# Five of sixteen key/value preparation tiles moved into a state-space loop, with the spread of C through one PSUM bank in two halves

## The chip, the cores and the metric

The kernel runs on one NeuronCore of a Trainium2 chip. The metric is the device time of one execution in microseconds. The engines are named as the profile names them: PE (TensorE, matmul), PEld (its weight load), DVE (VectorE), ACT (ScalarE), POOL (GpSimd) and SP (SyncE, which here issues nearly all DMAs). PSUM, the accumulator memory that PE writes, has eight banks of 128 x 512 fp32.

## The reference

The program computes a model of two layers on x (64 sequences of 32 steps, 128 wide) with a context of 257 rows for each sequence. Its order is

```python
x = x + cross_attention_0(layernorm(x), ctx)
x = x + state_space(layernorm(x))
x = x + ffn_0(layernorm(x))          # quantised weights and activations, depthwise convolution
x = x + cross_attention_1(layernorm(x), ctx, mask)
x = x + recurrent_attention(layernorm(x))
x = x + routed_ffn(layernorm(x))     # one of eight experts
```

Two parts matter here. The state-space layer computes, for 16 states n of each of 128 channels, along time,

```python
h = exp(A[:, n] * dt) * h + dt * B[n] * x     # a scan over time
y = y + h * C[n]
```

The second cross-attention needs, for each sequence, keys `ctx @ w_k + b_k` and values `ctx @ w_v`. They depend on the context and on weights alone, so they can be computed at any time before that layer.

## The kernel before

The stages run one after the other (functions `a_*` to `f_*`, one for each engine). Every engine has its own list of instructions, written out by hand, and executes it in order; semaphores (`wait_ge`, `then_inc`) tie the lists together. The order in a list is thus the order in which these functions issue, and nothing else rearranges it.

**The state-space loop** (stage B) has 32 turns, q = 0 to 31: 16 states for each of two halves of the 2048 columns, 1024 columns at a time. In a turn
- PE spreads row B of the state over all partitions into two banks (`spread_B`, L638, two bf16 matmuls of 512 columns), which are double buffered (banks 0 to 3), and row C into banks 4 and 5 (`spread_C`, L638 too), which are one buffer of two banks;
- ACT computes the decay `exp(A dt)` for turn q + 3 (`decay`, L699) into one of four buffers, and copies C from PSUM to SBUF (`out_of_psum`, L707), into one of four buffers;
- DVE multiplies B by dt x in PSUM (`drive`, L752), and scans (L769) into one of two buffers;
- POOL multiplies the scan's result by C (L600) into one of four buffers;
- PE adds that product into banks 6 and 7 by an identity matmul (`summed`, L632, two fp32 matmuls of 512 columns).

**The key and value tiles.** There are 16 tiles of four sequences. A tile is loaded by SP (L514, two buffers), and is worked off in five units: three key units (L550, one fp32 matmul of 344 columns; ACT adds the bias and copies, L570) and two value units (L546, four fp32 matmuls of 128 columns; ACT copies, L567). Units take banks 5 and 7 in turn. SP then writes the tile to a scratch tensor in HBM (L525 and L527, five DMAs), and the staging buffer of tile t is used again by tile t + 2, whose first ACT copy waits for these writes. The load of tile t + 2 waits until PE has read tile t. The first two loads wait for the writes of the mask (L510), since they share a buffer.

In the kernel before, all 16 tiles lie in stage C, the first feed-forward layer: four at its start (`K_FIRST = 4`), one after each of the four groups of quantised activations, and eight between the 16 matmuls L935 of the first product. In that middle part DVE takes each product out of PSUM (L875), ACT makes the middle tap of the convolution (L995), DVE the two others (L863), and ACT the silu (L987). When the fourth silu is done, PE goes on with L945.

Of the kernel before, what the change touches and what calls it, by code (L numbers as in the profile page):

```python
# [17 lines left out]
ACT = mybir.ActivationFunctionType  # L18
# [6 lines left out]
P = 128  # L25
B, S, D = 64, 32, 128
T = B * S
NT = T // P
CH = 512
# [90 lines left out]
def build_program(nc, x_d, ctxl_d, ctxlT_d, ctxT_d, mask_d, w_d, v_d, r_d, c_d, we_d, out_d):  # L120
    with ExitStack() as ctx:
# [13 lines left out]
        def banks(i, n):  # L135
            return psum[:, i * CH:(i + n) * CH]
# [329 lines left out]
        HT = T // 2  # L466
        b_a = [t[:, i * HT:(i + 1) * HT] for t in b_a for i in range(2)]
        b_u = [banks(0, 2), banks(2, 2)]
        b_C, b_Y = banks(4, 2), banks(6, 2)
        LAST = 2 * NSTATE - 1  # L470
        b_h = [rb_.take(HT) for _ in range(2)]
        b_hc = [rb_.take(HT) for _ in range(4)]
# [57 lines left out]
            sp.dma_start(vlast_d.rearrange("b c d -> b (c d)"), k_vl.rearrange("p c d -> p (c d)"))\  # L530
              .then_inc(sem("k_out"), 16)

        K_FIRST = 4
        k_bank = (bank[5], bank[7])

        def keys_pe(pe, tiles):
            for t in tiles:
                pe.wait_ge(sem(f"in{t % 2}"), X_IN + 16 * (t // 2 + 1))
                for u in range(5):
                    i = 5 * t + u  # L540
                    if i >= 2:
                        pe.wait_ge(sem("k_s"), i - 1)
                    if u >= 3:
                        for k in range(4):
                            at = ((u - 3) * 2 + k // 2) * K2P + k % 2 * P
                            ins = pe.matmul(k_bank[i % 2][:, k * P:(k + 1) * P], k_ctx[t % 2][:, at:at + P], w("xv"),  # L546
                                            start=True, stop=True)
                        ins.then_inc(sem("k_p"), 1)
                        continue
                    pe.matmul(k_bank[i % 2][:, 0:KU], w("xk"), k_ctx[t % 2][:, u * KU:(u + 1) * KU],  # L550
                              start=True, stop=True).then_inc(sem("k_p"), 1)

        def last_values_pe(pe):
            pe.wait_ge(sem("once_load"), 2 * 16)
# [1 line left out]
            pe.matmul(k_bank[0][0:B, 0:D], k_lT, w("xv"), start=True, stop=True).then_inc(sem("k_p"), 1)  # L556
            pe.wait_ge(sem("k_s"), K_UNITS + 4)

        def keys_act(act, tiles):
            for t in tiles:  # L560
                for u in range(5):
                    i = 5 * t + u
                    act.wait_ge(sem("k_p"), i + 1)
                    if u == 0 and t >= 2:
                        act.wait_ge(sem(f"k_w{t % 2}"), 5 * 16 * (t // 2))
                    if u >= 3:
                        act.activation(k_vs[t % 2][:, (u - 3) * CH:(u - 2) * CH], k_bank[i % 2], ACT.Copy)\  # L567
                           .then_inc(sem("k_s"), 1)
                        continue
                    act.activation(k_st[t % 2][:, u * KU:(u + 1) * KU], k_bank[i % 2][:, 0:KU], ACT.Identity,  # L570
                                   bias=vec("xbk")).then_inc(sem("k_s"), 1)

        def last_values_act(act):
            act.wait_ge(sem("k_p"), K_UNITS + 1)
# [5 lines left out]
        def b_pool(pool):  # L580
            ln_pool(pool, 1)

            pool.wait_ge(sem("ln_xn"), 2 * NC)
            pool.wait_ge(sem("ln_T"), 2 * NC)
            pool.tensor_tensor(xn_tok[:, :, :], xn_tok[:, :, :],
                               row("bout").unsqueeze(1).broadcast_to([P, NT, D]), ALU.add)\
                .then_inc(sem("b_res"), 1)
            pool.tensor_tensor(x_tok[:, :, :], x_tok[:, :, :],
                               row("beta").unsqueeze(1).broadcast_to([P, NT, D]), ALU.add)\
                .then_inc(sem("b_res"), 1)  # L590
            pool.wait_ge(sem("once_load"), 2 * 16)
            pool.memset(k_vl, 0.0).then_inc(sem("k_m"), 1)
            pool.memset(k_mf[:, :, K2], 0.0).then_inc(sem("k_m"), 1)
            pool.tensor_copy(k_mf[:, :, 0:K2], k_mask[:, :, 0:K2]).then_inc(sem("k_m"), 1)
            for q in range(2 * NSTATE):
                pool.wait_ge(sem("b_c"), q + 1)
                pool.wait_ge(sem("b_scan"), q + 1)
                if q >= 4:
                    pool.wait_ge(sem("b_yadd"), q - 3)
                pool.tensor_tensor(b_hc[q % 4], b_c[q % 4], b_h[q % 2], ALU.mult).then_inc(sem("b_hc"), 1)  # L600
            ln_pool(pool, 2)

        def b_pe(pe):
# [29 lines left out]
                                    start=(n == 0), stop=(n == NSTATE - 1), skip_group_check=True)  # L633
                ins.then_inc(sem("b_yadd"), 1)

            def spread(out, row_, hf):
                for c in range(2):
                    ins = pe.matmul(out[:, c * CH:(c + 1) * CH], b_sel[:, row_:row_ + 1].broadcast_to([P, P]),  # L638
                                    b_part[:, hf * HT + c * CH:hf * HT + (c + 1) * CH], start=True, stop=True)
                return ins  # L640

            def spread_B(q):
                if q >= 2:
                    pe.wait_ge(sem("b_scan"), q - 1)
                spread(b_u[q % 2], q % NSTATE, q // NSTATE).then_inc(sem("b_B"), 1)

            def spread_C(q):
                if q >= 1:
                    pe.wait_ge(sem("b_c"), q)
                spread(b_C, NSTATE + q % NSTATE, q // NSTATE).then_inc(sem("b_C"), 1)  # L650

            spread_B(0)
            spread_C(0)
            for q in range(LAST + 1):
                if q < LAST:
                    spread_B(q + 1)
                    spread_C(q + 1)
                if q >= 2:
                    summed(q - 2)
            summed(LAST - 1)  # L660
            summed(LAST)
            pe.wait_ge(sem("b_scan"), LAST + 1)
# [8 lines left out]
        def b_act(act):  # L671
# [29 lines left out]
                               scale=b_aneg[:, n:n + 1]).then_inc(sem("b_a"), 1)  # L701

            def out_of_psum(q):
                act.wait_ge(sem("b_C"), q + 1)
                if q >= 4:
                    act.wait_ge(sem("b_hc"), q - 3)
                act.activation(b_c[q % 4], b_C, ACT.Copy).then_inc(sem("b_c"), 1)  # L707

            for q in range(4):
                decay(q)  # L710
# [1 line left out]
            out_of_psum(0)  # L712
            for q in range(1, 2 * NSTATE):
                out_of_psum(q)
                if q + 3 < 2 * NSTATE:
                    decay(q + 3)

# [188 lines left out]

        def c_pe(pe):
            pe.wait_ge(sem("b_yz"), 2)
            keys_pe(pe, range(K_FIRST))
            pe.wait_ge(sem("dve_once"), ONCE["c_wsum"])  # L910
            pe.matmul(bank[0][:, 0:2], c_ones, c_wsum, start=True, stop=True).then_inc(sem("pe_once"), 1)
            pe.wait_ge(sem("dve_once"), ONCE["c_identb"])
            for c in range(NC):
                pe.wait_ge(sem("c_scale"), c + 1)
                if c >= 1:
                    pe.wait_ge(sem("c_R"), c)
                    pe.wait_ge(sem("c_qT"), c)
                for t in range(4):
                    ins = pe.matmul(bank[4][:, t * P:(t + 1) * P],
                                    c_dq[:, 4 * c + t:4 * c + t + 1].broadcast_to([P, P]), ident,  # L920
                                    start=True, stop=True)
                ins.then_inc(sem("c_Rp"), 1)
                pe.wait_ge(sem("c_q"), c + 1)
                for t in range(4):
                    ins = pe.transpose(bank[6][:, t * 64:(t + 1) * 64].bitcast(BF16), c_q[:, 4 * c + t, :],
                                       c_identb)
                ins.then_inc(sem("c_qt"), 1)
                keys_pe(pe, [K_FIRST + c])
            pe.wait_ge(sem("c_wq"), 2)
            for k in range(16):  # L930
                j, c = k // 4, k % 4
                pe.wait_ge(sem("c_qT"), c + 1)
                if k >= 4:
                    pe.wait_ge(sem("c_hp"), k - 3)
                pe.matmul(bank[k % 4], c_w1q[:, j * P:(j + 1) * P], c_qT[:, c * CH:(c + 1) * CH],  # L935
                          start=True, stop=True).then_inc(sem("c_h"), 1)
                if k % 2:
                    keys_pe(pe, [K_FIRST + NC + k // 2])
            last_values_pe(pe)
            pe.wait_ge(sem("c_hp"), 16)  # L940
            pe.wait_ge(sem("c_hs"), 4)
# [31 lines left out]
            down(NT - 1)  # L973

        def c_act(act):
            keys_act(act, range(K_FIRST))
            for c in range(NC):
                act.wait_ge(sem("c_Rp"), c + 1)
                act.activation(c_R[:, c * CH:(c + 1) * CH], bank[4], ACT.Copy).then_inc(sem("c_R"), 1)
                act.wait_ge(sem("c_qt"), c + 1)  # L980
                act.activation(c_qT[:, c * CH:(c + 1) * CH], bank[6][:, 0:CH // 2].bitcast(BF16), ACT.Copy)\
                   .then_inc(sem("c_qT"), 1)
                keys_act(act, [K_FIRST + c])

            def silu(j):
                act.wait_ge(sem("c_side"), 2 * j + 2)
                act.activation(c_hs[j], c_t[j % 2], ACT.Silu).then_inc(sem("c_hs"), 1)  # L987

            for j in range(4):
                keys_act(act, [K_FIRST + NC + 2 * j])  # L990
                if j >= 2:
                    silu(j - 2)
                    act.wait_ge(sem("c_hs"), j - 1)
                act.wait_ge(sem("c_hp"), 4 * j + 4)
                act.activation(steps(c_t[j % 2]), c_hp[j % 2][:, :, 1:S + 1], ACT.Identity,  # L995
                               scale=vec("convw", 3 * j + 1), bias=vec("convb", j)).then_inc(sem("c_mid"), 1)
                keys_act(act, [K_FIRST + NC + 2 * j + 1])
            last_values_act(act)
            silu(2)
            silu(3)  # L1000
# [1017 lines left out]
```

## Time and profile before

| | |
|---|---|
| median of 3 runs | 1038.5 us (1033.53 to 1039.49) |
| profiled execution | 1042.19 us, of which the span of the records is 1040.3 us |
| PE busy | 766.3 us (74%) |
| DVE busy | 647.4 us (62%) |
| ACT busy | 474.8 us (46%) |
| POOL busy | 405.2 us (39%) |
| granted PE clock, mean | 0.871 |
| state-space loop, first to last scan start | 116.0 to 226.8 us |
| stage C, from the first key unit to L945 | 238.15 to 357.19 us |

Shares over the whole span mix six stages with different limits. How to read the rows further down: a timeline row gives the start in us from the start of the span, the duration in us, the engine, the line of the kernel, the instruction, what it writes and reads with shapes, how many instructions the row merges (x), and in brackets how long the engine was idle before it and which instruction released it. An fp32 matmul shows as two records, a bf16 matmul as one. A record of PE includes the time until its last value is written, so consecutive records overlap.

### The profile page before, as it was taken

The numbers are of one execution on the slowest core, as the hardware profiler recorded it, in microseconds if no ns is written. First come the engines' busy times: TensorE is split into PE (matmuls) and PEld (weight loads), VectorE is DVE, ScalarE is ACT, GpSimd is POOL, SyncE is SP. The second block draws the span as 40 slices with busy tenths as digits, with TensorE's granted clock in tenths as the row PEclk, the third lists the DMA queues.
The fourth block names the chain that finished last, engine by engine and source line by source line (L and its number), as shares of the span: only waits on it lengthen the run. The fifth ranks groups of instructions, "written<-read, shape, count | busy, mean of one in ns | idle before, by whom it ended". The sixth has DMA issues, their size and how long they took to land.

```text
span 1040.3 us, 17371 instructions
## 1 busy us (share of the span) xinstructions
PE 766.3 (74%) x5978; PEld 470.5 (45%) x5987; DVE 647.4 (62%) x1361; ACT 474.8 (46%) x1049; POOL 405.2 (39%) x476
## 2 busy tenths in 40 slices
PE   4986477778476565999999998479998665606885
PEld 2653132236364462555555554313332464505775
DVE  4345999988815676677777776624345898722332
ACT  3656765534256563666766766023325131301111
POOL 3006366661100004888888887100000232154553
PEclk9998699999798776999999999689888757657998
DMA  9624930005388600333333332000003000017872
GB/s 262 245 76 123 235 112 1 0 1 180 120 249 244 193 16 1 87 107 114 107 107 107 107 107 77 1 0 10 11 10 86 28 2 3 1 69 255 271 256 87
DMA packets 64758, 105.76 MB, mean 102 GB/s; under 512 B 7914, under 2 KB 47980, under 8 KB 64448
## 3 DMA queue, kind: packets, MB, share of 16 engines
q1 hardware_dynamic: 59888, 83.79, 27.6%
q0 software_dynamic: 4816, 21.26, 5.9%
q8 instruction: 33, 0.54, 0.2%
q14 instruction: 21, 0.17, 0.1%
HBM read 72.35 MB, written 33.14 MB: 101 GB/s over the span
## 4 chain that ended last, share of the span: by engine, by line
PE 27%; DVE 14%; issue 13%; POOL 13%; DMA 6%; ACT 4%; POOLq 1%; SPq 1%; DVEq 0%; ACTq 0%
PE psum L1438 7%; POOL arena L1107 6%; POOL arena L1099 4%; PE psum L1796 3%; DMA arena<-sorted 3%; PE psum L546 3%; DVE arena L1663 2%; PE psum L1458 2%; DMA keys<-ring 2%; PE psum L550 2%; DVE ln_st L210 2%; PE psum L1806 1%; POOL sorted L1745 1%; DVE arena L1669 1%; PE psum L1499 1%
## 5 line engine op out<-in xcount | busy, mean ns | idle before, releaser
L1239 ACT ACTIVATE arena<-psum,arena 128x257 f32<-128x257 f32 x256 | 119.1, 471 | 69.7 <-DVE arena L1273 69.7
L1107 POOL TENSOR_TENSOR arena<-arena 128x512 f32<-128x512 f32 x128 | 133.1, 1040 | 41.2 <-DVE arena L1280 41.2
L227 POOL TENSOR_TENSOR ln_rstd<-ln_var,neg_half 128x4 f32<-128x4 f32 x32 | 32.5, 1015 | 259.2 <-DVE ln_var L215 259.2
L600 POOL TENSOR_TENSOR arena<-arena 128x1024 f32<-128x1024 f32 x32 | 75.4, 2358 | 55.8 <-DVE arena L769 35.2
L1273 DVE TENSOR_REDUCE arena<-psum 128x2 f32<-128x514 f32 x128 | 87.9, 688 | 13.6 <-PE psum L1148 13.0
L1158 PE MATMUL psum<-constants,arena 128*128 128x128 f32 x512 | 85.0, 289 | 15.5 <-POOL arena L1107 13.3
L1148 PE MATMUL psum<-ring,arena 64*128 64x257 f32 x512 | 91.5, 435 | 4.2 <-POOL arena L1099 2.7
L1425 POOL TENSOR_TENSOR arena<-arena 128x1024 f32<-128x1024 f32 (+3 forms) x16 | 19.3, 1208 | 182.7 <-DVE arena L1669 182.7
L1158 PEld LDWEIGHTS psum<-constants,arena 128*128 128x128 f32 x512 | 54.5, 142 | 64.3 <-POOL arena L1107 45.0
L769 DVE TENSOR_TENSOR_SCAN arena<-arena,psum 128x1024 f32<-128x1024 f32 x32 | 73.2, 2286 | 2.8
L1438 PE MATMUL psum<-ring,weights 128*128 128x512 f32 (+2 forms) x128 | 69.1, 672 | 7.1 <-ACT ring L1578 5.4
L632 PE MATMUL psum<-arena,constants 128*128 128x512 f32 x128 | 60.3, 594 | 4.4 <-POOL arena L600 3.0
L638 PE MATMUL psum<-arena 128*128 128x512 bf16 x123 | 35.2, 408 | 38.4 <-DVE arena L769 20.5
L1825 ACT ACTIVATE arena<-psum 128x512 f32<-128x512 f32 x23 | 13.7, 597 | 104.4 <-PE psum L1796 104.4
L1099 POOL TENSOR_TENSOR arena<-constants,arena 128x128 f32<-128x128 f32 x128 | 56.3, 461 | 3.0 <-ACT arena L1233 3.0
L699 ACT ACTIVATE arena<-arena 128x992 f32<-128x992 f32 x32 | 35.6, 1120 | 41.3 <-DVE arena L769 35.9
L550 PE MATMUL psum<-ring,weights 128*128 128x344 f32 x96 | 37.7, 503 | 20.3 <-ACT ring L570 20.1
L1629 DVE SCALAR_TENSOR_TENSOR ring<-psum,vectors,ring 128x512 f32<-128x512 f32 x20 | 15.0, 750 | 59.1 <-PE psum L1458 57.7
L1148 PEld LDWEIGHTS psum<-ring,arena 64*128 64x128 f32 x512 | 39.3, 187 | 27.4 <-issue 21.5
L1280 DVE RECIPROCAL arena<-arena 128x2 f32<-128x2 f32 x128 | 20.3, 159 | 50.0 <-ACT arena L1239 50.0
L238 PE MATMUL psum<-constants,xn_tok 128*128 128x128 f32 x80 | 20.4, 424 | 41.3 <-DVE xn_tok L220 41.2
L1239 ACT ACTIVATION_READ_ACCUMULATOR arena<-psum,arena 128x1 f32 x256 | 50.2, 196 | 0.0
(289 smaller groups left out, 1722.8 us busy)
## 6 DMA issues: line engine op xcount, KB each, us to landing
ring<-keys SPq DMA_DIRECT2D x64, 386.0 KB, 3.0
arena<-in_ctxT SPq DMA_DIRECT2D x16, 516.0 KB, 4.4
keys<-ring SPq DMA_DIRECT2D x16, 516.0 KB, 9.9
ring<-in_ctxT SPq DMA_DIRECT2D x16, 516.0 KB, 4.1
keys<-ring SPq DMA_DIRECT2D x64, 129.0 KB, 3.8
keys<-ring SPq DMA_DIRECT2D x8, 512.0 KB, 4.9
keys<-v_tok SPq DMA_DIRECT2D x8, 512.0 KB, 4.9
sorted<-blank SPq DMA_DIRECT2D x1, 2967.0 KB, 11.6
```

The costliest lines, as they stand in the source:

```text
L550: pe.matmul(k_bank[i % 2][:, 0:KU], w("xk"), k_ctx[t % 2][:, u * KU:(u + 1) * KU], start=True, stop=True).then_inc(sem("k_p"), 1)
L600: pool.tensor_tensor(b_hc[q % 4], b_c[q % 4], b_h[q % 2], ALU.mult).then_inc(sem("b_hc"), 1)
L632: ins = pe.matmul(b_Y[:, c * CH:(c + 1) * CH], ident, b_hc[q % 4][:, c * CH:(c + 1) * CH], start=(n == 0), stop=(n == NSTATE - 1), skip_gr ...
L699: act.activation(steps(b_a[q % 4])[:, :, 1:S], steps(b_dt[:, hf * HT:(hf + 1) * HT])[:, :, 1:S], ACT.Exp, scale=b_aneg[:, n:n + 1]).then_i ...
L769: dve.tensor_tensor_scan(b_h[q % 2], b_a[q % 4], b_u[q % 2], 0.0, ALU.mult, ALU.add)\
L1099: ins = pool.tensor_tensor(d_qb[j % 2][:, h * P:(h + 1) * P].rearrange("p (h s) -> p h s", s=S), const(sel).rearrange("p (h s) -> p h s", ...
L1107: pool.tensor_tensor(d_p[j % 2][:, cs, 0:KB * P], d_p[j % 2][:, cs, 0:KB * P], d_rs[j % 2][:, cs].unsqueeze(2).broadcast_to([P, 2, KB * P] ...
L1148: ins = pe.matmul(bank[2 * half + i][:, 0:K2], d_qb[j % 2][rows, half * P:(half + 1) * P], d_keys[j % 4][rows, half * K2P:half * K2P + K2] ...
L1158: ins = pe.transpose(bank[4 + half][:, (c * KB + k) * P:(c * KB + k + 1) * P], d_p[j % 2][:, 2 * half + c, k * P:(k + 1) * P], ident)
L1239: ins = act.activation(d_p[j % 2][:, c, 0:K2], bank[c][:, 0:K2], ACT.Exp, bias=d_nmax[j % 2][:, c:c + 1], accum_out=d_sum[j % 2][:, c:c + 1])
L1273: dve.tensor_reduce(d_nmax[j % 2][:, cs], banks(2 * half, 2).rearrange("p (c k) -> p c k", c=2)[:, :, 0:K2], AX.X, ALU.max, negate=True).t ...
L1438: ins = pe.matmul(bank[2 + o[0] % 6][0:m, :], lhsT, rhs, start=True, stop=True)
```

## The change

Five tiles, that is 25 units, move from stage C into the state-space loop: turn q of PE's loop, for q = 6 to 30, ends with unit q - 6, and turn q of ACT's loop, for q = 7 to 31, has that of unit q - 7 between the copy of C and the decay. All of these units use bank 5. So that this bank is free, C no longer has two banks, but one (bank 4), through which its two halves pass one after the other: half 1 is spread when ACT has copied half 0. `K_FIRST` goes from 4 to 2, and the tiles between the 16 matmuls of the first product from 8 to 5.

```diff
-        b_C, b_Y = banks(4, 2), banks(6, 2)
+        b_C, b_Y = bank[4], banks(6, 2)
...
-        K_FIRST = 4
+        K_EARLY, K_FROM, K_FIRST, K_MID = 25, 6, 2, 5
         k_bank = (bank[5], bank[7])
...
+        def k_into(i):
+            return k_bank[0] if i < K_EARLY else k_bank[i % 2]
+
+        def keys_pe(pe, units):
+            for i in units:
+                t, u = divmod(i, 5)
+                if u == 0:
+                    pe.wait_ge(sem(f"in{t % 2}"), X_IN + 16 * (t // 2 + 1))
+                if i >= 1:
+                    pe.wait_ge(sem("k_s"), i if i <= K_EARLY else i - 1)
...
-                pool.wait_ge(sem("b_c"), q + 1)
+                pool.wait_ge(sem("b_c"), 2 * q + 2)
...
-            def spread_C(q):
-                if q >= 1:
-                    pe.wait_ge(sem("b_c"), q)
-                spread(b_C, NSTATE + q % NSTATE, q // NSTATE).then_inc(sem("b_C"), 1)
-
+            def spread_C(q, c):
+                if q or c:
+                    pe.wait_ge(sem("b_c"), 2 * q + c)
+                spread(b_C, NSTATE + q % NSTATE, q // NSTATE, c).then_inc(sem("b_C"), 1)
+
+            spread_C(0, 0)
             spread_B(0)
-            spread_C(0)
+            spread_C(0, 1)
             for q in range(LAST + 1):
                 if q < LAST:
+                    spread_C(q + 1, 0)
                     spread_B(q + 1)
-                    spread_C(q + 1)
+                    spread_C(q + 1, 1)
                 if q >= 2:
                     summed(q - 2)
+                if 0 <= q - K_FROM < K_EARLY:
+                    keys_pe(pe, [q - K_FROM])
...
             def out_of_psum(q):
-                act.wait_ge(sem("b_C"), q + 1)
-                if q >= 4:
-                    act.wait_ge(sem("b_hc"), q - 3)
-                act.activation(b_c[q % 4], b_C, ACT.Copy).then_inc(sem("b_c"), 1)
+                for c in range(2):
+                    act.wait_ge(sem("b_C"), 2 * q + c + 1)
+                    if q >= 4:
+                        act.wait_ge(sem("b_hc"), q - 3)
+                    act.activation(b_c[q % 4][:, c * CH:(c + 1) * CH], b_C, ACT.Copy).then_inc(sem("b_c"), 1)
...
                 out_of_psum(q)
+                if 0 <= q - 1 - K_FROM < K_EARLY:
+                    keys_act(act, [q - 1 - K_FROM])
                 if q + 3 < 2 * NSTATE:
                     decay(q + 3)
...
-            keys_pe(pe, range(K_FIRST))
+            for t in range(K_FIRST):
+                keys_pe(pe, k_units(K_EARLY // 5 + t))
...
-                if k % 2:
-                    keys_pe(pe, [K_FIRST + NC + k // 2])
+                if k % 3 == 1:
+                    keys_pe(pe, k_units(NT - K_MID + k // 3))
...
             for j in range(4):
-                keys_act(act, [K_FIRST + NC + 2 * j])
+                keys_act(act, k_units(NT - K_MID + (0, 1, 3, 4)[j]))
...
-                keys_act(act, [K_FIRST + NC + 2 * j + 1])
+                if j == 1:
+                    keys_act(act, k_units(NT - K_MID + 2))
```

PE's list in two turns of the state-space loop, before (L638 spreads B and C, L632 is the identity matmul):

```order
L638 MATMUL psum<-arena 128x512 [waits b_scan]
L638 MATMUL psum<-arena 128x512
L638 MATMUL psum<-arena 128x512 [waits b_c]
L638 MATMUL psum<-arena 128x512
L632 MATMUL psum<-arena,constants 128x512 [waits b_hc]
L632 MATMUL psum<-arena,constants 128x512
```

and the same turn in the changed program, from q = 7 on (L642 spreads, L637 is the identity matmul, L556 a key unit):

```order
L642 MATMUL psum<-arena 128x512 [waits b_c]
L642 MATMUL psum<-arena 128x512 [waits b_scan]
L642 MATMUL psum<-arena 128x512
L642 MATMUL psum<-arena 128x512 [waits b_c]
L637 MATMUL psum<-arena,constants 128x512 [waits b_hc]
L637 MATMUL psum<-arena,constants 128x512
L556 MATMUL psum<-ring,weights 128x344 [waits k_s]
```

The first L642 is half 0 of C, the next two are B, the fourth is half 1 of C, which now stands behind a wait for ACT's copy of half 0, with the identity matmuls, the unit and the next turn's B queued behind it.

ACT's list in the same loop, before (L707 copies C, L699 is the decay):

```order
L707 ACTIVATE arena<-psum 128x1024 [waits b_C]
L699 ACTIVATE arena<-arena 128x32x31 [waits b_scan]
```

and in the changed program (L717 copies a half of C, L575 a key unit, L708 is the decay):

```order
L717 ACTIVATE arena<-psum 128x512 [waits b_hc,b_C] x2
L575 ACTIVATE ring<-psum,vectors 128x344 [waits k_p]
L708 ACTIVATE arena<-arena 128x32x31 [waits b_scan]
L717 ACTIVATE arena<-psum 128x512 [waits b_hc,b_C] x2
```

The copy of the unit, which waits for PE, stands ahead of the decay and of the next turn's half 0 of C.

## Rows read from the trace of the kernel before

**Rows 1.** Timeline, one turn of the loop; columns as described above.

```profile
204.53 1.21 DVE L752 TENSOR_TENSOR psum<-psum,arena 128x1024 f32<-128x1024 f32 x1
204.65 1.12 ACT L699 ACTIVATE arena<-arena 128x992 f32<-128x992 f32 x1 [1.38 <-DVE arena L769]
204.67 1.04 PE L638 MATMUL psum<-arena 128*128 128x512 bf16 x4 [0.75 <-DVE arena L769]
204.75 2.37 POOL L600 TENSOR_TENSOR arena<-arena 128x1024 f32<-128x1024 f32 x1 [1.13 <-DVE arena L769]
205.54 1.88 PE L632 MATMUL psum<-arena,constants 128*128 128x512 f32 x4
205.83 2.29 DVE L769 TENSOR_TENSOR_SCAN arena<-arena,psum 128x1024 f32<-128x1024 f32 x1
```

**Rows 2.** Busy time by stretch (loop, then stage C); the number behind POOL is PE's clock.

```profile
190.00:205.00 15.00, 11.35 (x34) 4.50 (x35) 14.64 (x10) 8.84 (x9) 9.70 (x5) 1.00 0.00 0
296.00:311.00 15.00, 10.24 (x51) 7.85 (x51) 2.58 (x4) 7.55 (x12) 0.00 (x0) 0.89 0.83 253
311.00:327.00 16.00, 12.27 (x70) 8.85 (x70) 8.48 (x8) 9.98 (x16) 0.00 (x0) 1.00 0.89 267
```

**Rows 3.** Timeline, start of the loop.

```profile
114.67 4.16 ACT L699 ACTIVATE arena<-arena 128x992 f32<-128x992 f32 x4 [5.35 <-DVE arena L745]
118.22 1.21 DVE L752 TENSOR_TENSOR psum<-psum,arena 128x1024 f32<-128x1024 f32 x1
118.74 1.00 ACT L707 ACTIVATE arena<-psum 128x1024 f32<-128x1024 f32 x1
119.80 1.89 PE L638 MATMUL psum<-arena 128*128 128x512 bf16 x4 [6.92 <-ACT arena L707]
```

**Rows 4.** Scans: all (duration min/median/max in ns, first and last start), and turn 5.

```profile
L769 DVE TENSOR_TENSOR_SCAN arena<-arena,psum x32: 2274/2287/2289, 116.0 to 226.8; 128x1024 f32<-128x1024 f32 x32
...
133.55 2.29 DVE L769 TENSOR_TENSOR_SCAN arena<-arena,psum 128x1024 f32<-128x1024 f32 x1
```

**Rows 5.** Context loads: SP's issue of the first two, and time to landing.

```profile
139.32 0.84 SPq L514 DMA_DIRECT2D ring<-in_ctxT  x2
...
DMA to landing us min/median/max: 3.4/4.1/5.7
```

**Rows 6.** Timeline, units of tiles in stage C.

```profile
288.00 0.98 ACT L570 ACTIVATE ring<-psum,vectors 128x344 f32<-128x344 f32 x2 [0.45 <-DMA keys<-ring]
289.28 1.96 PE L546 MATMUL psum<-weights,ring 128*128 128x128 f32 x16
290.37 0.60 ACT L567 ACTIVATE ring<-psum 128x512 f32<-128x512 f32 x1 [0.34 <-PE psum L546]
339.17 2.22 PE L550 MATMUL psum<-ring,weights 128*128 128x344 f32 x6
339.95 1.12 ACT L570 ACTIVATE ring<-psum,vectors 128x344 f32<-128x344 f32 x2 [0.42 <-PE psum L550]
```

**Rows 7.** Timeline, start of stage C on DVE.

```profile
258.79 0.16 DVE L838 TENSOR_SCALAR arena<-psum 128x2 f32<-128x2 f32 x1 [3.07 <-PE psum L911]
```

**Rows 8.** Timeline, middle part of stage C: first eviction, third L935, then L945.

```profile
296.64 1.29 DVE L875 TENSOR_TENSOR arena<-psum,arena 128x512 f32<-128x512 f32 x2 [13.73 <-remote]
303.96 0.63 PE L935 MATMUL psum<-arena 128*128 128x512 bf16 x1
357.19 1.08 PE L945 MATMUL psum<-constants,arena 128*128 128x128 f32 x4 [4.33 <-ACT arena L987]
```

**Rows 9.** Groups from 296.3 to 357.1: busy us, mean ns, idle before.

```profile
L863 DVE SCALAR_TENSOR_TENSOR arena<-arena,vectors 128x2048 f32<-128x2048 f32 x8 | 18.7, 2348 | 0.4
L570 ACT ACTIVATE ring<-psum,vectors 128x344 f32<-128x344 f32 x24 | 12.4, 541 | 9.2 <-PE psum L550 5.2 <-DMA keys<-ring 3.9
L995 ACT ACTIVATE arena<-arena,vectors 128x2048 f32<-128x2048 f32 x4 | 8.4, 2096 | 2.2 <-DVE arena L875 2.1
L987 ACT ACTIVATE arena<-arena 128x2048 f32<-128x2048 f32 x4 | 7.5, 1910 | 0.0
```

More of the change, by code:

```diff
@@ L531, in b_sp, with k_units @@
               .then_inc(sem("k_out"), 16)
-        K_FIRST = 4
+        K_EARLY, K_FROM, K_FIRST, K_MID = 25, 6, 2, 5
         k_bank = (bank[5], bank[7])
[L536 to L551, printed above, removed]
+        def k_units(t):
+            return range(5 * t, 5 * t + 5)
+        def k_into(i):
[7 more added lines that the diff above has]
+                    pe.wait_ge(sem("k_s"), i if i <= K_EARLY else i - 1)
+                if u >= 3:
+                    for k in range(4):
+                        at = ((u - 3) * 2 + k // 2) * K2P + k % 2 * P
+                        ins = pe.matmul(k_into(i)[:, k * P:(k + 1) * P], k_ctx[t % 2][:, at:at + P], w("xv"),
+                                        start=True, stop=True)
+                    ins.then_inc(sem("k_p"), 1)
+                    continue
+                pe.matmul(k_into(i)[:, 0:KU], w("xk"), k_ctx[t % 2][:, u * KU:(u + 1) * KU],
+                          start=True, stop=True).then_inc(sem("k_p"), 1)
         def last_values_pe(pe):
@@ L557, in last_values_pe, with keys_act @@
             pe.wait_ge(sem("k_s"), K_UNITS + 4)
[L559 to L571, printed above, removed]
+        def keys_act(act, units):
+            for i in units:
+                t, u = divmod(i, 5)
+                act.wait_ge(sem("k_p"), i + 1)
+                if u == 0 and t >= 2:
+                    act.wait_ge(sem(f"k_w{t % 2}"), 5 * 16 * (t // 2))
+                if u >= 3:
+                    act.activation(k_vs[t % 2][:, (u - 3) * CH:(u - 2) * CH], k_into(i), ACT.Copy)\
+                       .then_inc(sem("k_s"), 1)
+                    continue
+                act.activation(k_st[t % 2][:, u * KU:(u + 1) * KU], k_into(i)[:, 0:KU], ACT.Identity,
+                               bias=vec("xbk")).then_inc(sem("k_s"), 1)
         def last_values_act(act):
@@ L634, in summed, with spread @@
                 ins.then_inc(sem("b_yadd"), 1)
[L636 to L640, printed above, removed]
+            def spread(out, row_, hf, c):
+                return pe.matmul(out, b_sel[:, row_:row_ + 1].broadcast_to([P, P]),
+                                 b_part[:, hf * HT + c * CH:hf * HT + (c + 1) * CH], start=True, stop=True)
             def spread_B(q):
@@ L644, in spread_B @@
                     pe.wait_ge(sem("b_scan"), q - 1)
-                spread(b_u[q % 2], q % NSTATE, q // NSTATE).then_inc(sem("b_B"), 1)
-            def spread_C(q):
-                if q >= 1:
-                    pe.wait_ge(sem("b_c"), q)
-                spread(b_C, NSTATE + q % NSTATE, q // NSTATE).then_inc(sem("b_C"), 1)
+                for c in range(2):
+                    ins = spread(b_u[q % 2][:, c * CH:(c + 1) * CH], q % NSTATE, q // NSTATE, c)
+                ins.then_inc(sem("b_B"), 1)
+            def spread_C(q, c):
[3 more added lines that the diff above has]
+            spread_C(0, 0)
             spread_B(0)
-            spread_C(0)
+            spread_C(0, 1)
             for q in range(LAST + 1):
                 if q < LAST:
+                    spread_C(q + 1, 0)
                     spread_B(q + 1)
-                    spread_C(q + 1)
+                    spread_C(q + 1, 1)
                 if q >= 2:
                     summed(q - 2)
+                if 0 <= q - K_FROM < K_EARLY:
+                    keys_pe(pe, [q - K_FROM])
             summed(LAST - 1)
@@ L703, in out_of_psum @@
             def out_of_psum(q):
-                act.wait_ge(sem("b_C"), q + 1)
-                if q >= 4:
-                    act.wait_ge(sem("b_hc"), q - 3)
-                act.activation(b_c[q % 4], b_C, ACT.Copy).then_inc(sem("b_c"), 1)
+                for c in range(2):
+                    act.wait_ge(sem("b_C"), 2 * q + c + 1)
+                    if q >= 4:
+                        act.wait_ge(sem("b_hc"), q - 3)
+                    act.activation(b_c[q % 4][:, c * CH:(c + 1) * CH], b_C, ACT.Copy).then_inc(sem("b_c"), 1)
             for q in range(4):
@@ L927, in c_pe @@
                 ins.then_inc(sem("c_qt"), 1)
-                keys_pe(pe, [K_FIRST + c])
+                keys_pe(pe, k_units(K_EARLY // 5 + K_FIRST + c))
             pe.wait_ge(sem("c_wq"), 2)
@@ L975, in c_act @@
         def c_act(act):
-            keys_act(act, range(K_FIRST))
+            for t in range(K_FIRST):
+                keys_act(act, k_units(K_EARLY // 5 + t))
             for c in range(NC):
@@ L982, in c_act @@
                    .then_inc(sem("c_qT"), 1)
-                keys_act(act, [K_FIRST + c])
+                keys_act(act, k_units(K_EARLY // 5 + K_FIRST + c))
             def silu(j):
```

## The prediction

> **What bounds the kernel now.** I read three views: the timeline of one turn of the state-space loop, the busy time by stretch, and the timeline and groups of stage C, where the moved tiles lie today. In the loop the reader is to see that DVE never rests: the product starts at 204.53, the scan at 205.83, and 1.21 + 2.29 us make a turn of 3.50 us [rows 1]. DVE is busy 14.64 of 15 us [rows 2]. The others have room: in a turn ACT works about 2.1 us (decay 1.12, copy of C 1.00 [rows 1, 3]), POOL 2.37, and PE from 204.67 to 207.42, about 2.6 us of issue. In stage C the reader is to see DVE waiting: 3.07 us for a small matmul that stands behind the first four tiles [rows 7], and in the middle part 60.55 us from the first eviction to L945 [rows 8], while DVE has there only 8 x 2.35 us of convolution and 16 evictions of about 0.65. So room in the loop, and work in the way in stage C. What decides is not the room but what a turn now waits for.
>
> **The new ring of waits in the loop.** Follow half 1 of C on PE. Behind it stand the identity matmuls of the turn, then the unit. ACT's next work is the copy of that unit, then the decay, then half 0 of the next C. And PE's next half 1 of C waits for just that copy. Every step waits for the one before, on one engine or across, and it is one turn long, so a turn can't be shorter than this ring. Its steps:
> - half 1 of C: 0.22 us. Four such matmuls stand ahead of L632 for 0.87 us (204.67 to 205.54) [rows 1].
> - identity matmuls: four records, 1.71 us to the next issue, 0.43 each (1.88 less the 0.17 or so of the last one's way out) [rows 1].
> - unit, from its first matmul to the start of ACT's copy: a key unit 0.78 (339.17 to 339.95), a little more with a wait ahead of it, so 0.83; a value unit 1.09 (289.28 to 290.37) [rows 6].
> - ACT's copy of the unit, to the start of the next instruction: 0.98 for two, less 0.55 for the last, is 0.43, say 0.44; the value copy 0.60, so 0.50 [rows 6].
> - decay: (4.16 - 1.12) / 3 = 1.02 us [rows 1, 3].
> - half 0 of C, 512 columns, until done: 0.60, as the value copy of the same shape [rows 6]. PE starts about 0.06 us after such a copy ends (118.74 + 1.00 to 119.80) [rows 3].
>
> The sum is 4.88 us with a key unit and 5.20 us with a value unit, against DVE's 3.50. Bounds for it: the lower takes 0.78 for the unit and finds another 0.2 us in waits that overlap, 4.6 and 4.9; the upper gives each of the two crossings 0.1 us more and the clock a few short drops, 5.1 and 5.5. I take the sum, since all of its terms are rows of the same shapes.
>
> **How much of it lands on the end.** The ring begins with unit 0 and the lead of the other engines is short: B is spread behind the unit, so DVE's next product waits for it at the second turn after. Four decay buffers don't help, as the late one is B.
> - Start of the loop. C's two halves now need ACT before B of turn 1 may follow, and ACT first does four decays, to 118.83 [rows 3]. Then, at the clock that PE has there (four bf16 matmuls in 1.89 us against 1.04 later [rows 1, 3]): copy to 119.34, half 1 to 120.0, copy to 120.6, half 0 of turn 1, and B of turn 1 ready at 122.1. The product of turn 1 stood at 118.22 [rows 3]. Cost 3.9 us; with the full clock 2.7.
> - Scan 5 then ends at 133.55 + 2.29 + 3.9 = 139.7 [rows 4]. The decay, the copy of half 0 (1.8 us in all), half 1 and the identity matmuls follow, and unit 0 is due at 143.5. Its tile lands at 139.32 + 4.1 = 143.4 [rows 5], just in time; at the slowest landing, 5.7, it is 1.6 late.
> - From unit 0 the copies, the decay and half 0 take 3.0 us: half 1 of turn 7's ring at 146.5. From there 22 turns bring it to PE's turn 29: 14 key units and 8 value units (units 1 to 22), 14 x 4.88 + 8 x 5.20 = 109.9, so 256.4. Identity matmuls, unit 23, half 0 and B of turn 31 with their way out add 3.6; the product and the last scan 1.3 + 2.29: the loop ends at 263.6. Before it ended at 226.8 + 2.3 = 229.1 [rows 4]. **The loop costs 34.5 us.** In it the 2.5 us that DVE spends between the two halves of the columns vanish, as DVE then waits anyway.
>
> The 25 units' own PE time (0.57 or 0.98 each) and the second copy of C (0.60 + 0.50 against 1.00) are in the ring. The moved tiles' DMAs, one load and five writes each on SP's queue, lie beside a loop in which the DMA share is 0.00 [rows 2]; a tile has five turns, some 25 us. If that cover went, they would hold up a unit by the time of a landing, 4.1 us.
>
> **What stage C gives back.**
> - Its start: two tiles instead of four ahead of L911, so DVE's wait of 3.07 us goes [rows 7]; what is late next is DVE itself, whose chain runs on to the first group. 3.0 us. The four groups with one tile each stay as they are.
> - Its middle: five tiles instead of eight. Counted from the first eviction (296.64): the first tile, whose copies wait for writes as now, frees PE at 7.3 (303.96) [rows 8]. Evictions to 9.3, middle tap 2.1 to 11.4, second tile 3.9 to 15.3 (estimated from its five units [rows 6]), evictions to 16.9, tap to 19.0, third tile to 22.9, fourth right behind it to 27.4, table load (1.28 in the trace) and silu 1.9 to 30.6, tap to 32.7, fifth tile to 38.5 (after PE has stood idle, at the lower clock), silu to 40.4. DVE meanwhile evicts to 39.4 and does the last two convolutions, 4.7 each, to 49.0; the last silu ends at 50.9, L945 at 51.1 [rows 9]. Against 60.55: 9.4 us. Bounds: all three tiles' ACT time and waits gone, 3 x (22.6 + 19.3) / 8 = 15.7 (22.6 is the copies' busy time, 19.3 the idle time ahead of them, key and value copies together); or only half of my figure, 4.7, if the waits regroup.
>
> **Sum.** 34.5 - 3.0 - 9.4 = +22.1 us. On the profiled execution's 1042.2 us this gives 1064.3. That execution is 3.7 us above the median of the runs shown, 1038.5; from the median it is **1060.5 us, 2% slower**.
>
> **A rule against the change.** PE is busy 11.35 of 15 us in the loop at a clock of 1.00 [rows 2]; in the ring its work is 3.2 of about 5 us, with one gap of some 1.7 us in each turn. Rows speak both ways on such a duty: 10.24 of 15 us went with 0.89, 12.27 of 16 with 1.00 [rows 2]. At the lower level a ring would be about 2.5 us longer (0.22 + 1.71 + 0.57 doubled), 22 turns 55 us. The Trainium skill (TensorE: Matmul & The Clock Gate, section "A second HAM failure mode: psum-queue depth-cycling") says that bf16 matmuls of 512 columns that cycle through PSUM banks idle so often between groups that the clock swings between its two levels. By the trace before, the loop, which does cycle so, holds 1.00; no row has it with the longer gap.
>
> **The rivals.**
> - The loop keeps DVE's pace (chance 0.08). The four buffers of C and of decay and the two of B absorb the ring. For it: PE's 3.2 us and ACT's 2.7 us of a turn both fit into 3.50. Against it: no buffer stands between half 1 of one turn and the next. Then only the 3.9 us of the start are lost: 1038.5 + 3.9 - 12.4 = 1030.0, not slower. The point that decides is a ring of 4.0 us: 22 turns at 4.0 and the 12.4 us of gain cancel.
> - The clock falls to its lower level in the loop (0.10): if throughout, 1060.5 + 55 = 1115; in a quarter of the turns 1074.
> - The middle of stage C gives nothing (0.07), because its end is DVE's convolutions and the last silu: 1060.5 + 9.4 = 1070.
> - The forecast as worked out: 0.75.
>
> **Numbers.** The forecast is 1060.5. Below it: the ring's lower bound 0.28 x 22 = 6.2, the start at full clock 1.2, the middle 3 better: 1050. Above: the ring's upper bound 0.25 x 22 = 5.5, a late landing 1.6, the middle 4.7 less: 1072; a clock that falls in a quarter of the turns takes it to 1077. Range 1050 to 1077; outside are the first rival and a clock low throughout. One per cent, 10.4 us, is about what a measurement of this kernel tells from no change. Slower by more (above 1048.9): 0.92; within 1%: 0.05 and faster: 0.03, both from the first rival and from what I may have overlooked.
>
> **What the profile after would show.** The loop's last scan should start near 261, not 227; in turns 10 to 30 scans should stand about 5 us apart, DVE idle some 1.4 us ahead of each product, released by the spread of B on PE, whose half 1 of C is released by ACT's copy of half 0, and ACT's unit copy by PE. A distance of 3.5 would prove the ring wrong, one of 7 the clock. The first product pair should be 3 to 4 us later than now. In stage C, DVE shouldn't wait ahead of the scaling that follows L911, and first eviction to L945 should be near 51 us. The forecast is wrong if ACT's unit copy finds its unit long done, or if the decay is not in the way of half 0.

## The result, and the profile after

The changed kernel takes 1056.9 us in the median of 6 runs (1053.67 to 1064.48), the kernel before, run beside it and before it, 1035.2 us (1029.32 to 1039.49). The ratio is 1.0197, 95% interval 1.0158 to 1.0236: slower by 2.0%, clear of no change, about 20.4 us by the ratio and 21.7 us by the difference of the medians. Whether it is more than 2% the interval doesn't tell. The forecast was +22.1 us on 1038.5.

The scans of the changed kernel (durations in ns, first and last start), to be held against [rows 4]:

```profile
L781 DVE TENSOR_TENSOR_SCAN arena<-arena,psum x32: 2280/2286/2289, 118.6 to 262.0; 128x1024 f32<-128x1024 f32 x32
```

The first scan starts 2.6 us later than before, by what goes on ahead of the loop, which the change doesn't touch. From first to last scan start it is 143.4 us instead of 110.8, with each scan as long as before. One turn with a value unit, from the timeline (start, duration; in brackets the idle time and who ended it), against [rows 1]:

```profile
183.49 0.39 PE L642 MATMUL psum<-arena 128*128 128x512 bf16 x1 [1.49 <-ACT arena L717]
183.71 1.88 PE L637 MATMUL psum<-arena,constants 128*128 128x512 f32 x4
...
185.43 1.05 PE L552 MATMUL psum<-weights,ring 128*128 128x128 f32 x8
...
186.52 0.60 ACT L572 ACTIVATE v_tok<-psum 128x512 f32<-128x512 f32 x1 [2.01 <-PE psum L552]
187.01 1.11 ACT L708 ACTIVATE arena<-arena 128x992 f32<-128x992 f32 x1
187.17 1.23 DVE L764 TENSOR_TENSOR psum<-psum,arena 128x1024 f32<-128x1024 f32 x1 [1.52 <-PE psum L642]
188.03 0.59 ACT L717 ACTIVATE arena<-psum 128x512 f32<-128x512 f32 x1
...
188.67 0.39 PE L642 MATMUL psum<-arena 128*128 128x512 bf16 x1 [1.54 <-ACT arena L717]
```

This is the ring of the prediction in a row: half 1 of C, identity matmuls, unit, ACT's copy of the unit, decay, half 0, half 1 again. 183.49 to 188.67 is 5.18 us; its steps are 0.22, 1.72, 1.09, 0.49, 1.02 and 0.64. Who waited for whom from 146 to 262 us (total, times, longest):

```profile
PE psum L642 <- ACT arena L717: 34.2, 24, 1.5
ACT ring L575 <- PE psum L556: 25.5, 15, 1.7
DVE psum L764 <- PE psum L642: 24.1, 19, 1.6
```

Every engine now waits in a turn of the ring, DVE too, which in a turn of before never did. And PE's clock (the number behind POOL) in a stretch of it:

```profile
182.00:218.00 36.00, 24.57 (x94) 12.55 (x94) 27.55 (x17) 19.48 (x29) 17.21 (x8) 1.00 0.16 47
```

In stage C the rows that answer to [rows 7, 8], all from the timeline; L850 is the scaling that stood at L838, L887 the eviction, L948 PE's product, L958 what L945 was:

```profile
291.31 0.16 DVE L850 TENSOR_SCALAR arena<-psum 128x2 f32<-128x2 f32 x1
...
330.97 1.29 DVE L887 TENSOR_TENSOR arena<-psum,arena 128x512 f32<-128x512 f32 x2 [15.53 <-PE psum L948]
...
332.82 0.98 ACT L575 ACTIVATE ring<-psum,vectors 128x344 f32<-128x344 f32 x2 [1.47 <-DMA keys<-v_tok]
...
335.90 0.81 PE L948 MATMUL psum<-arena 128*128 128x512 bf16 x3
...
379.38 3.01 PE L958 MATMUL psum<-constants,arena 128*128 128x128 f32 x13 [12.27 <-ACT arena L1001]
```

DVE no longer waits ahead of the scaling, and from the first eviction to L958 it is 48.4 us instead of 60.55.

The stretch that holds all that the change touches runs from the first scan to DVE's first reduction after L945. Each kernel has one such trace. I call it the stretch and use it below, since it leaves out what differs from run to run elsewhere. By pieces, in us:

| | before | changed | difference |
|---|---|---|---|
| first to last scan start | 110.8 | 143.4 | +32.6 |
| last scan to DVE's weight sums | 26.9 | 27.4 | +0.5 |
| weight sums to first group of activations | 17.8 | 14.7 | -3.1 |
| first group to first eviction | 25.15 | 26.96 | +1.8 |
| first eviction to first reduction | 61.7 | 49.5 | -12.1 |
| together | 242.3 | 261.9 | +19.6 |

### The profile page after: what moved, and what is told of

Its sections match the earlier page's. It is cut to its first block, busy times and chain, and to the rows that moved or that the text cites. A ratio compares the mean times of both kernels' runs of the same rounds, so it can differ in the third digit from the quotient of the medians.

```text
span 1056.9 us, 17439 instructions
## 1 busy us (share of the span) xinstructions
PE 765.6 (72%) x5987; PEld 468.2 (44%) x5987; DVE 649.2 (61%) x1361; ACT 476.3 (45%) x1081; POOL 405.1 (38%) x476
## 4 chain that ended last, share of the span: by engine, by line
PE 28%; DVE 16%; issue 13%; POOL 12%; ACT 4%; DMA 4%; POOLq 1%; SPq 0%; DVEq 0%; ACTq 0%
PE psum L1453 6%; POOL arena L1122 6%; POOL arena L1114 4%; PE psum L1811 3%; DMA arena<-sorted 3%; DVE arena L1678 2%; PE psum L637 2%; DVE ln_st L210 2%; PE psum L552 2%; PE psum L1473 2%; DVE xn_tok L220 1%; PE psum L1821 1%; POOL sorted L1760 1%; PE psum L556 1%; PE psum L1514 1%
## 5 line engine op out<-in xcount | busy, mean ns | idle before, releaser
L1254 ACT ACTIVATE arena<-psum,arena 128x257 f32<-128x257 f32 x256 | 119.1, 471 | 70.3 <-DVE arena L1288 70.3
L642 PE MATMUL psum<-arena 128*128 128x512 bf16 x128 | 41.8, 413 | 55.0 <-ACT arena L717 45.0
L1453 PE MATMUL psum<-ring,weights 128*128 128x512 f32 (+2 forms) x128 | 66.0, 645 | 7.1 <-ACT ring L1593 5.4
L637 PE MATMUL psum<-arena,constants 128*128 128x512 f32 x128 | 61.6, 607 | 0.0
L764 DVE TENSOR_TENSOR psum<-psum,arena 128x1024 f32<-128x1024 f32 x32 | 39.2, 1224 | 28.0 <-PE psum L642 27.9
L642 PEld LDWEIGHTS psum<-arena 128*128 128x128 bf16 x128 | 12.6, 101 | 86.4 <-ACT arena L717 63.8
L1811 PE MATMUL psum<-arena,ring 128*128 128x128 f32 x368 | 50.6, 295 | 0.0
```

The costliest lines, as they stand in the source:

```text
L637: ins = pe.matmul(b_Y[:, c * CH:(c + 1) * CH], ident, b_hc[q % 4][:, c * CH:(c + 1) * CH], start=(n == 0), stop=(n == NSTATE - 1), skip_gr ...
L642: return pe.matmul(out, b_sel[:, row_:row_ + 1].broadcast_to([P, P]), b_part[:, hf * HT + c * CH:hf * HT + (c + 1) * CH], start=True, stop ...
L1254: ins = act.activation(d_p[j % 2][:, c, 0:K2], bank[c][:, 0:K2], ACT.Exp, bias=d_nmax[j % 2][:, c:c + 1], accum_out=d_sum[j % 2][:, c:c + 1])
L1453: ins = pe.matmul(bank[2 + o[0] % 6][0:m, :], lhsT, rhs, start=True, stop=True)
L1811: ins = pe.matmul(bank[2 * half + b][:, k * P:(k + 1) * P], ring[:, slot, at:at + P], f_xe[b], start=True, stop=True)
```

## The experiments

Ratios are to the kernel before, run on the same chip, with 95% intervals. "Loop" is first to last scan start, "stretch" the whole of the table above, 242.3 us in the kernel before.

**C in halves, no unit in the loop.** `K_EARLY` is 0, the 16 tiles are in stage C in the places they had.

```diff
-        K_EARLY, K_FROM, K_FIRST, K_MID = 25, 6, 2, 5
+        K_EARLY, K_FROM, K_FIRST, K_MID = 0, 6, 4, 8
```

> C goes through one bank in two halves, but all sixteen tiles stay in stage C. The ring theory: without a unit nothing ties one turn to the next for longer than 3.50 us, so only the start of the loop is longer (second scan 7.5 us after the first instead of 3.5); first to last scan start 110.8 + 4.0 = 114.8 us, stage C as before, total 0.3 to 0.5% over before. Rival, the one bank itself slows every turn: scans over 3.5 us apart throughout, total nearer to the changed kernel.

Ratio 1.0043 (1.0008 to 1.0079). Loop 114.8 us: the second scan starts 7.49 us after the first, all others but one follow at 3.50. (The exception is the pause, in which DVE changes from one half of the columns to the other, 5.79 us as before.) The single bank costs 3.94 us at the start, and nothing in a turn without a unit. The other 28.6 us are due to the units.

**ACT copies the unit behind the decay.**

```diff
-                if 0 <= q - 1 - K_FROM < K_EARLY:
-                    keys_act(act, [q - 1 - K_FROM])
                 if q + 3 < 2 * NSTATE:
                     decay(q + 3)
+                if 0 <= q - 1 - K_FROM < K_EARLY:
+                    keys_act(act, [q - 1 - K_FROM])
```

> As the changed kernel, but on ACT the copy of the unit stands behind the decay, not ahead of it. Same work on every engine. The ring theory: the decay (1.02 us) leaves the ring, which is then 3.8 us with a key unit and 4.15 us with a value unit; first to last scan start falls from 143.4 us by 18 to 21 us to about 124, total about 1037. Rival, the loop is slow because of the work added to PE and ACT or its contention: no change, 143 us.

Ratio 0.9976 (0.9937 to 1.0014). Loop 122.6 us, turns of 3.81 to 3.86 and 4.13 to 4.17: just the 1.02 us of a decay less than 4.82 to 4.88 and 5.13 to 5.18, with the same work. The rival, that the added work as such makes the loop slow, falls.

**PE does the unit ahead of the identity matmuls.**

```diff
+                if 0 <= q - K_FROM < K_EARLY:
+                    keys_pe(pe, [q - K_FROM])
                 if q >= 2:
                     summed(q - 2)
-                if 0 <= q - K_FROM < K_EARLY:
-                    keys_pe(pe, [q - K_FROM])
```

> As the changed kernel, but on PE the unit stands ahead of the two identity matmuls, not behind them. Same work on every engine. The ring theory: the 1.72 us of the identity matmuls leave the ring, which is then 3.1 us (key unit) and 3.5 us (value unit), not over the 3.50 us of DVE: scans 3.5 us apart, first to last scan start about 115 us, total about 1029, below before by some 0.7%. Rival, the work added to PE and ACT or its contention: scans about 5 us apart as in the changed kernel, 143 us.

Ratio 0.9992 (0.9958 to 1.0025). Loop 119.1 us, 24 us less than the changed kernel by the order of two steps on PE. But where the ring has taken hold the turns are 3.59 and 3.90 us, not 3.50, and the ratio didn't fall to 0.993. The timeline of a turn shows a second ring:

```profile
166.20 0.39 PE L642 MATMUL psum<-arena 128*128 128x512 bf16 x1 [0.26 <-ACT arena L717]
166.43 0.74 PE L556 MATMUL psum<-ring,weights 128*128 128x344 f32 x2
...
167.01 1.88 PE L637 MATMUL psum<-arena,constants 128*128 128x512 f32 x4
...
168.72 0.81 PE L642 MATMUL psum<-arena 128*128 128x512 bf16 x3
169.14 0.60 ACT L717 ACTIVATE arena<-psum 128x512 f32<-128x512 f32 x1 [0.37 <-PE psum L642]
...
169.79 0.39 PE L642 MATMUL psum<-arena 128*128 128x512 bf16 x1 [0.26 <-ACT arena L717]
```

PE's list takes 2.52 us (166.20 to 168.72), then half 0 goes to ACT and back, 1.07 us, with only B beside it: 3.59.

**Three tiles in the loop.** `K_EARLY` 15, `K_FIRST` 4.

> Three tiles (15 units) in the loop instead of five; four at the start of stage C instead of two. The ring theory: ten turns fewer at 4.8 to 5.2 us instead of 3.5, so first to last scan start about 131 us (143.4 less 10 x 1.47, and a little back for DVE's pause between the halves of the columns); the 3.07 us ahead of the small matmul in stage C come back; total about 1048. Rival, a fixed price for having units in the loop at all: 143 us stay.

Ratio 1.0146 (1.0084 to 1.0207). Loop 132.1 us, 11.3 less for ten units fewer. In the ring the turns are 4.82 to 5.19 us, about 4.3 where it begins and ends, the rest 3.50, so there is no fixed price. The ratio is 0.5 points below the changed kernel's, where I had expected 0.9; the stretch, 253.7 us, is 8.2 us shorter, which would be 0.8.

**Start reordered** (on top of the early unit). ACT: decay 0, C of turn 0, decays 1 and 2. PE: B of turn 1 ahead of half 1 of C.

> The unit ahead of the identity matmuls as in the run before, and the start of the loop reordered: ACT copies C of turn 0 after its first decay instead of after four, and PE spreads B of turn 1 ahead of half 1 of C. If the later second scan is due to B of turn 1 standing behind two copies that stand behind four decays, second scan 3.5 us after the first, first to last scan start from 119.1 to about 115.5 us. Rival, it is PE's lower clock at that place: second scan stays 6 to 7.5 us after the first.

Ratio 1.000 (0.997 to 1.003). The second scan did come 3.52 us after the first, but the next turns took 4.73, 3.80 and 5.05, and the loop 119.2 us as before. The wait was moved by a few turns, not removed: my expectation of 115.5 us missed.

**Half 0 early** (on top of the last).

```diff
                     spread_C(q + 1, 1)
+                if 0 <= q - K_FROM < K_EARLY:
+                    keys_pe(pe, [q - K_FROM])
+                if q + 1 < LAST:
+                    spread_C(q + 2, 0)
                 if q >= 2:
                     summed(q - 2)
```

> As the run with the reordered start, and half 0 of the next C spread ahead of the identity matmuls as well. In the run with the early unit turns are 3.59 and 3.90 us. If these are PE's own list (0.22 + 0.57 or 0.89 + 1.72 us) plus the round trip of half 0 to ACT and back (1.07 us), which stood behind it, then the round trip goes beside the identity matmuls, turns are 3.50 us throughout, first to last scan start 112 to 113 us, total about 11 us below before (ratio 0.989). Rival, PE or ACT is at its limit there: 3.59 and 3.90 stay.

Ratio 0.9942 (0.9905 to 0.9978), where I had expected 0.989. From turn 8 on all turns are 3.50 us, but for the pause: with all 25 units in it, the loop runs at DVE's pace. Loop 115.8 us, not 112 to 113, as the start still loses 3.4 and the pause 1.4. Unit 0 has its tile with little to spare:

```profile
142.63 0.85 PE L556 MATMUL psum<-ring,weights 128*128 128x344 f32 x2 [0.41 <-DMA ring<-in_ctxT]
```

**Seven tiles first.** The kernel before with its loop untouched; `K_FIRST` 7, five tiles between the products.

> The kernel before with its loop unchanged, and only the places of the tiles in stage C changed: seven at the start instead of four, five between the matmuls of the first product instead of eight, in the places of the changed kernel. If the middle part is shorter because of the three tiles fewer, first reduction after L945 comes 49 to 52 us after the first eviction, not 61.7, and the start is longer by three tiles, some 14 us; total 0.1 to 0.5% over before. Rival, the middle part is bound by DVE's convolutions and the silus, or was shorter for the tiles being in the loop: 55 us or more.

Ratio 1.0118 (1.0061 to 1.0176), where I had expected at most 1.005. Loop 110.8. First eviction to first reduction 52.7 us, not 61.7: of the 12.1 us gained in the middle, 9 come with three tiles fewer, wherever they went. In the seven other runs with the loop's 25 units and the changed kernel's stage C this piece took 50.0 to 52.3 us, so the other 3 us lie near what it differs by from run to run. The start is another matter: seven tiles in a row cost DVE 24.17 us of waiting instead of 3.07 [rows 7], 21 more, not 14:

```profile
280.88 0.16 DVE L838 TENSOR_SCALAR arena<-psum 128x2 f32<-128x2 f32 x1 [24.17 <-PE psum L911]
```

In this row of tiles ACT waits for the writes of the tile before last, and in the wait below PE's clock falls. PE stood idle for 2.60 us ahead of 263.40, its granted clock from 263.4 to 266 us was 0.50, the lower level (1.2 GHz), and the eight matmuls of the two value units took 3.62 us instead of 1.96 [rows 6]:

```profile
262.80 0.98 ACT L570 ACTIVATE ring<-psum,vectors 128x344 f32<-128x344 f32 x2 [2.90 <-DMA keys<-ring]
264.71 3.62 PE L546 MATMUL psum<-weights,ring 128*128 128x128 f32 x16
264.95 0.55 ACT L570 ACTIVATE ring<-psum,vectors 128x344 f32<-128x344 f32 x1 [1.17 <-PE psum L550]
```

**Two banks first** (on top of half 0 early, with ACT's four decays first again).

```diff
+        def c_half(q, c):
+            return bank[4 + (c if q < K_FROM else 0)]
...
```

> As the run with half 0 early, but turns 0 to 5, in which bank 5 holds no unit yet, keep C in banks 4 and 5 and the order that PE had before, and ACT does its four decays first again. If the loss at the start is due to the single bank alone, second scan 3.5 us after the first and all turns up to 17 at 3.50 us; first to last scan start 112.2 us (110.8, and 1.4 for the longer pause between the halves of the columns), total 3.5 us below the run with half 0 early, ratio to before about 0.991. Rival, the order on PE costs something of its own: 115 us stay.

Ratio 0.9963 (0.9938 to 0.9988), where I had expected 0.991. The start is right: 3.51, 3.58, 3.50. But one later interval is 7.39 us, and the loop 116.2 us, not 112.2. A loop that starts faster comes to unit 0 ahead of its tile:

```profile
139.63 0.84 SPq L514 DMA_DIRECT2D ring<-in_ctxT  x2
...
142.86 1.51 PE L560 MATMUL psum<-ring,weights 128*128 128x344 f32 x2 [4.05 <-DMA ring<-in_ctxT]
```

**Units from turn 7 on** (on top of the last): `K_FROM` 7, and ACT copies the last unit behind the loop.

> As the run with two banks first, but the units begin one turn later: PE has them in turns 7 to 31, ACT copies the last one behind the loop. In the run before, the first scan interval after turn 6 was 7.39 us, and PE waited 4.05 us for the landing of the first context tile, whose load waits for the mask's writes. If that landing alone is at fault, the turn costs 0.5 us at most, first to last scan start 112.3 to 113 us, ratio to before about 0.993. Rival, the first unit of the loop costs a turn by its place in the order: 116 us stay.

Ratio 0.9911 (0.9876 to 0.9945). The loop is 115.6 us, its longest interval but the pause 6.79. That is the rival's number (116), not mine (112.3 to 113), but not for the rival's reason: PE still waits 3.15 us for the tile, which in this run was loaded later (issued 24.8 us after the first scan, not 22.8), so the run didn't take the landing out of the way, and by itself settles nothing. What speaks for the landing is the record of the wait in both runs, 4.05 and 3.15 us beside intervals that are 3.89 and 3.29 us too long, and half 0 early, where unit 0 stood in the same turn and the same place, waited 0.41 us, and the interval was 3.66. An earlier load, ahead of the mask's writes, needs another buffer and wasn't tried.

This run, half 0 early and two banks first have intervals that lie below 1 and overlap. Their stretches are 235.2, 235.2 and 234.3 us against 242.3 before, so in this part all three are some 7 to 8 us faster; which is best is open.

**The changed kernel again.**

> The changed kernel again, beside the run above on the same chip: ratio to before 1.02, first to last scan start 143.4 us, turns of 4.82 to 5.18 us, as in its first profile.

Ratio 1.0278 (1.0232 to 1.0324), loop 143.5 us, turns of 4.82 to 5.19. The loop repeats to 0.2 us and the stretch to 1.3 us (263.2 against 261.9), but the ratio is 0.8 points above the first one and their intervals hardly touch. So the total also differs by something outside the stretch, which I haven't traced, and the intervals of the ratios don't cover it: differences of less than a per cent between the ratios above are not to be relied on.

## Why the prediction held, and where it missed

- **The ring.** Forecast 4.88 and 5.20 us; the distances of the scans are 4.82 to 4.88 and 5.13 to 5.18. Two orders of the same work shortened the turn: one by just the step that it moved, the 1.02 us of decay, the other, which moved the identity matmuls' 1.72 us, by 1.23 us, up to the next limit, the second ring. So two of its steps are shown by taking them out, and all of them stand in the rows of the turn above, so it is not the length alone that agrees.
- **Its onset.** Unit 0 was due at 143.5, with the later start 146.1; it stood at 146.14. It did not wait for its tile, but the runs with a faster loop show how little was to spare: PE waited 0.41, 4.05 and 3.15 us for it.
- **The start of the loop.** Forecast 3.9 us, measured 3.97 (7.49 against 3.52), and 3.94 over the whole loop with C in halves alone. That it came from the single bank is supported by two banks first, where it vanished with the four decays still ahead; the reordering without the second bank only shifted it.
- **The loop as a whole.** Forecast +34.5, measured +32.6. This term was 1.9 us too large: ACT has no decay left to do after turn 28, so the last interval is 4.13 us and not 5.13, and the other turns were on average 0.04 us shorter than the sum, 0.9 us over 22 turns.
- **The pause between the halves** (2.5 us of DVE). It made one interval of 9.60 us, and three of 3.50 followed, until DVE had caught up with the ring: hidden, as said. With the ring gone it is back, and longer, 7.19 against 5.79 in half 0 early: DVE's first instruction of the pause, which reads the sums from PSUM, waits 1.32 us for PE's identity matmuls (L637), where before it waited for nothing.
- **Stage C, start.** Forecast 3.0, measured 3.1.
- **Stage C, groups.** "The four groups stay as they are" failed by 1.8 us. ACT waited 1.38 us for a tile's writes in the last group instead of not at all, while a wait of 0.45 us in the third group was gone, and PE's clock over the first groups was lower, 0.72 against 0.78:

```profile
304.00:318.00 14.00, 12.18 (x64) 9.67 (x65) 10.28 (x41) 6.64 (x13) 0.00 (x0) 0.72 0.25 75
```

(changed kernel; before, 271.5 to 284.5 us had 0.78). That the clock is due to PE standing idle longer ahead of it, with two tiles instead of four, is argued, not shown. And part of the 1.8 us may be what this piece differs by: it took 25.0 to 25.8 us in the three traces with four tiles at the start, 25.6 to 27.0 us in those with two.
- **Stage C, middle.** The term of 9.4 us was too small; it measured 12.1. The mis-sized step is the first tile. I had it hold PE until 7.3 us, as before, when ACT's wait of 2.54 us for writes was followed by a fall of PE's clock. Now ACT waited 1.47 us there, the clock stayed at 1.00 (331 to 336 us), and PE was free at 4.9 (335.90 - 330.97). The tile's value matmuls, before and in the changed kernel:

```profile
300.85 3.33 PE L546 MATMUL psum<-weights,ring 128*128 128x128 f32 x16
334.11 1.96 PE L552 MATMUL psum<-weights,ring 128*128 128x128 f32 x16
```

The 2.4 us of that step are nearly all of the 2.7: 1.1 of shorter wait and 1.4 of clock. With the tiles at the start instead of in the loop the gain was 9.0, and there PE's clock fell in the second tile and the third (3.06 and 2.68 us for the same matmuls). Why ACT's waits for the writes differ from run to run isn't shown.
- **The sum.** The measured stretch is 19.6 us longer, 2.5 less than the forecast 22.1. The errors of 1.9 and 2.7 us lowered it, those of 1.8 and 0.5 us (last scan to the weight sums, which I had put at nothing) raised it. That they partly cancel is luck.
- **The rivals.** "The loop keeps DVE's pace" was wrong for this order, and right for another: with half 0 early the same work fits into 3.50 us. "The clock falls" was wrong: 1.00 in the ring, with PE busy 24.57 of 36 us and one idle gap of 1.5 us in each turn. "The middle gives nothing" was wrong too, by 12.1 us. By the rule of the Trainium skill (TensorE: Matmul & The Clock Gate, "A second HAM failure mode: psum-queue depth-cycling") the idle moments between groups of bf16 matmuls of 512 columns that cycle through PSUM banks make the clock swing. This trace doesn't agree with it: 1.00 in each of the three stretches of 36 us from 146 to 254 us.

## What to carry to other kernels

Room on every engine says whether work fits, not whether its order does. Before work is put into a tight loop, follow each instruction that waits for another engine back to itself one turn later, add up what its engines do in between, and compare with the bound of a turn; here that sum, from rows of the same shapes, gave the turn to 0.1 us (4.88 and 5.20 against 4.82 and 5.13 at the least). If it is too long, first look for a step that can change places within an engine's list: moving one matmul group ahead of another was worth 24 us here, halving a buffer's size cost 4. And a loop that gets faster uses up the lead of its loads: look for the next wait, which here was the first tile's landing.

## What the runs showed of the hardware

PE's clock stayed at its upper level (2.4 GHz) with an idle gap of 1.5 us in each turn of 5 us (granted 1.00 from 146 to 254 us). I had given a fall there one chance in ten. After single gaps in the tiles of stage C it went both ways: in seven tiles first PE stood idle 2.60 us and the next 2.6 us were granted 0.50; in the changed kernel it stood idle 2.95 us ahead of 347.62 and the tile behind the gap ran as fast as ever (1.96 us for its value matmuls, 1.00 from 349 to 356 us). So the length of one gap alone does not tell what the clock does next.
